# A two-way scan over a normalised feature map: host-side layout, one store per step, and all four samples in one scan

**Profile.** One profiled execution on the slowest core, in us unless ns is written; L12 is line 12 of the kernel. 1 busy time (PEld: TensorE's weight loads), 2 busy tenths in 40 slices (PEclk: granted clock), 3 DMA queues, 4 the chain that ended last, 5 costly groups with the idle time before them and its releaser, 6 DMA issues.

```text
span 426.3 us, 10441 instructions
## 1 busy us (share of the span) xinstructions
PE 370.0 (87%) x3264; PEld 367.7 (86%) x3264; DVE 329.7 (77%) x976; ACT 227.1 (53%) x831; POOL 9.2 (2%) x28
## 2 busy tenths in 40 slices
PE   0015989999999999999999999999999999999920
PEld 0015889999999999999999999999999999999920
DVE  3989588999866666666667899999999999999620
ACT  1001594655566666666666666666666666665510
POOL 0000131000000000000000000000000000000000
PEclk9999999999999999999999999999999999999985
DMA  7999920000000000000000000000000000001989
GB/s 262 434 426 420 415 112 2 1 0 0 1 0 0 0 0 0 0 0 0 0 0 2 2 0 0 0 0 0 0 0 0 0 0 0 0 0 43 413 348 379
DMA packets 5674, 34.73 MB, mean 81 GB/s; under 512 B 1056, under 2 KB 1056, under 8 KB 5152
## 3 DMA queue, kind: packets, MB, share of 16 engines
q1 hardware_dynamic: 4992, 34.60, 19.7%
q10 hardware_dynamic: 672, 0.00, 0.1%
HBM read 22.02 MB, written 12.58 MB: 81 GB/s over the span
## 4 chain that ended last, share of the span: by engine, by line
PE 82%; DMA 7%; ACT 3%; DVE 2%; SPq 1%; issue 1%; POOL 0%; DVEq 0%; POOLq 0%
PE psum L266 80%; DMA state<-in_conv_w 7%; PE psum L247 1%; SPq L216 1%; ACT state L327 1%; ACT above L306 1%; ACT below L308 1%; ACT state L330 1%; DVE bstat L363 0%; PE psum L250 0%; SPq L223 0%; DVE chan L366 0%; ACT scaled L333 0%; POOL inv_root L542 0%; DVE state L400 0%
## 5 line engine op out<-in xcount | busy, mean ns | idle before, releaser
L266 PE MATMUL psum<-state,w_t 128*128 (+1 forms) x3168 | 356.2, 275 | 2.9 <-DVE state L476 2.2
L266 PEld LDWEIGHTS psum<-state,w_t 128*128 128x128 f32 x3168 | 354.9, 192 | 4.3 <-DVE state L476 2.0
L306 ACT ACTIVATE above<-psum,bias 128x128 f32<-128x128 f32 (+1 forms) x396 | 145.2, 367 | 139.1 <-PE psum L266 138.4
L442 DVE TENSOR_TENSOR state<-above,state 128x128 f32 (+3 forms) x376 | 106.3, 285 | 54.3 <-ACT above L306 53.1
L308 ACT ACTIVATE below<-psum,neg_bias 128x128 f32<-128x128 f32 (+1 forms) x396 | 145.4, 367 | 0.0
L449 DVE SCALAR_TENSOR_TENSOR state<-below,neg_slope,state 128x128 f32 (+3 forms) x376 | 121.9, 345 | 6.9
L461 DVE TENSOR_TENSOR xio<-xio,state (+2 forms) x54 | 52.8, 978 | 1.8
L391 DVE TENSOR_SCALAR state<-xio,gstat 128x384 f32<-128x384 f32 (+2 forms) x72 | 35.9, 572 | 0.0
L363 DVE BATCH_NORM_STATS2 bstat<-xio 128x6 f32<-128x512 f32 x42 | 26.1, 680 | 8.1 <-DMA xio<-in_x 8.1
L250 PE MATMUL psum<-ident,xio 128*128 128x128 f32 x8 | 2.2, 433 | 30.5 <-DMA xio<-in_conv_w 30.5
L250 PEld LDWEIGHTS psum<-ident,xio 128*128 128x128 f32 x8 | 1.4, 216 | 30.9 <-issue 25.6
(11 more groups left out here) (28 smaller groups left out, 14.6 us busy)
## 6 DMA issues: line engine op xcount, KB each, us to landing
xio<-in_x SPq DMA_DIRECT2D x16, 768.0 KB, 13.6
out_y<-xio SPq DMA_DIRECT2D x4, 3072.0 KB, 13.5
xio<-in_conv_w SPq DMA_DIRECT2D x2, 2304.0 KB, 22.9
state<-in_conv_w SPq DMA_DIRECT2D x2, 2304.0 KB, 33.0
bias<-in_conv_b ACTq DMA_DIRECT2D x1, 2.0 KB, 5.9
slope<-in_prelu_a ACTq DMA_DIRECT2D x1, 0.5 KB, 8.0
```

Of the source, the lines that this page charges most:

```text
L266: mm = nc.tensor.matmul(psum[:, 4 * par + o, 0:2 * COLS], w_t[:, k, o * P:(o + 1) * P], xs[k], start=k == 0, stop=k == 3)
L306: nc.scalar.activation(above[:, par, o, c], z, ACT.Relu, bias=bias[:, o:o + 1], scale=1.0).then_inc(above_done, 1)
L442: nc.vector.tensor_tensor(sts[o], split(mode, above[:, par, o, c]), sts[o], ALU.add).then_inc(part_done, 1)
```

**Old kernel.**

| what | value |
|---|---|
| time, median of 3 runs | 429.04 us (428.53 to 429.28) |
| profiled execution: span | 426.3 us |
| PE busy | 370.0 us (87%) |
| VectorE busy | 329.7 us (77%) |
| ScalarE busy | 227.1 us (53%) |
| DMA traffic | 34.73 MB: 22.02 MB read, 12.58 MB written |
| DMA rate in the second to fifth fortieth of the span | 434, 426, 420, 415 GB/s |
| same, first fortieth | 262 GB/s |
| same, last four fortieths | 43, 413, 348, 379 GB/s |

**Reference program.**

```python
# x: (4, 512, 32, 48) float32; conv_w: (512, 512, 1, 9), only tap 4 is used
def _gn(v, G=32, eps=1e-05):           # group norm: 16 channels x 32 x 48 per group and sample
    ...
def step(prev, x_i):                   # prev, x_i: (4, 512, 32), one position along W
    y = jnp.einsum('oc,nch->noh', conv_w[:, :, 0, 4], prev) + conv_b[None, :, None]
    y = jnp.where(y >= 0, y, prelu_a * y)
    return y + x_i
# f = _gn(x): forward scan over the 48 positions of W, then a backward scan over its results
out = x + backward(forward(_gn(x)))
```

**Change tried.** The host now lays out the arrays: `x` as partition, sample, position, channel tile, row; the weights as the transposed middle tap alone; the output in the layout of `x`, turned back on the host. On the chip `x` comes in pieces of 16 positions of one sample (the last sample's end in 8, 4 and 4), and statistics are taken piece by piece as they land, ScalarE taking one of the four channel tiles of each 16-position piece. The sums over a group's channels are matmuls with a block matrix of 1/16 in place of transposes on VectorE. All four samples scan together in 94 slots of 128 columns. The first four positions are normalised before the scan, the others between its first steps. Each backward step's output is stored by itself.

```diff
-SKEW = 5
+PIECES = [[16, 16, 16], [16, 16, 16], [16, 16, 16], [16, 16, 8, 4, 4]]
+EARLY = 4
+LATER = 11
+AHEAD = 8
+PER_STEP = 4
...
-            for n in range(NG):
-                load_x(n)
-            w_rows = conv_w.rearrange("(o p) i a b -> o p (i a b)", p=P)
-            for o in range(KT):
-                sp.dma_start(w_raw(o), w_rows[o]).then_inc(w_loaded[o], 16)
-            sp.wait_ge(w_turned, 2)
-            for n in range(NG, N):
-                load_x(n)
...
+            for n in range(N):
+                for i, w0 in enumerate(starts(n)):
+                    steps = slice(w0, w0 + PIECES[n][i])
+                    sp.dma_start(xio[:, n, steps, :, :], x[:, n, steps, :, :]).then_inc(x_loaded[n][i], 16)
+            for k in range(KT):
+                sp.dma_start(w_t[:, k, :], w[k * P:(k + 1) * P, :]).then_inc(w_loaded[k], 16)
+            for i in range(W):
+                step = W - 1 - i
+                sp.wait_ge(out_ready, i + 1)
+                sp.dma_start(out[:, :, step, :, :], xio[:, :, step, :, :]).then_inc(stored, 16)
...
+            for n in range(N):          # TensorE
+                if n == N - 1:
+                    pe.wait_ge(x_loaded[n][1], 16)
+                    for _ in range(WARM_UP):
+                        nc.tensor.matmul(psum[:, 5, 0:P], same_group[:, :], same_group[:, :], start=True, stop=True)
+                pe.wait_ge(chan_done, n + 1)
+                nc.tensor.matmul(gmean[:, n, :], same_group[:, :], chan[:, n, :, 0],
+                                 start=True, stop=True).then_inc(gmean_done, 1)
...
+            for n in range(N):          # VectorE
+                for i in range(len(PIECES[n])):
+                    last = block_stats(n, i)
+                    if n > 0 and i == 0:
+                        deviations(n - 1)
+                    if n > 0 and i == 1:
+                        variance(n - 1)
+                    if n > 0 and i == 2:
+                        dve.wait_ge(rstd_done, n)
+                        dve.wait_ge(mean_kept, n)
+                        for k in range(KT):
+                            normalise(n - 1, k, 0, EARLY)
+                channel_stats(n, last)
+            deviations(N - 1)
+            variance(N - 1)
...
+            normalise_more(0, AHEAD)
...
+            for j in range(beside):     # 14 slots, four pieces of 11 positions x 32 in each
...
+                slot(True)(j, j % 2)
+                normalise_more(AHEAD + j * PER_STEP, AHEAD + (j + 1) * PER_STEP)
...
+            def slot_out(j, par):
+                slot(False)(j, par)
+                add_input(j, target(j, False)).then_inc(out_ready, 1)
```

More of the change, by code:

```diff
@@ L49, in scan_program, with sb @@
+LATER = 11
+AHEAD = 8
+PER_STEP = 4
+WARM_UP = 24
+ORDER = [("part", 0), ("whole", 0), ("part", 1), ("part", 2), ("whole", 1), ("whole", 2), ("part", 3), ("whole", 3)]
+def scan_program(nc, x, w, bias_in, slope_in, out):
+    _, N, W, KT, H = x.shape
+    COLS = N * H
+    FEAT = KT * COLS
+    C = KT * P
+    FWD = W - 1
+    STEPS = 2 * FWD
+    FULL = 512
+    BY_ACT = KT - 1
+    assert KT == 4 and N == 4 and FEAT == FULL
     with ExitStack() as ctx:
-        def sb(name, shape, dt=F32):
-            return ctx.enter_context(nc.sbuf_tensor(name, shape, dt))
+        def sb(name, shape):
+            return ctx.enter_context(nc.sbuf_tensor(name, shape, F32))
@@ L75, in scan_program @@
[L75 to L85, removed]
@@ new lines, in scan_program @@
+        mean = sb("mean", [P, N, KT])
+        rstd = sb("rstd", [P, N, KT])
+        psum = ctx.enter_context(nc.psum_tensor("psum", [P, 8, FULL], F32))
+        gmean = psum[:, 6, 256:256 + N * KT].rearrange("p (n k) -> p n k", n=N)
+        gvar = psum[:, 7, 256:256 + KT]
+        x_loaded = [[sem(f"x_loaded{n}_{i}") for i in range(len(PIECES[n]))] for n in range(N)]
+        w_loaded = [sem(f"w_loaded{k}") for k in range(KT)]
+        small_loaded = sem("small_loaded")
+        counts_set = sem("counts_set")
@@ L103, in scan_program @@
         part_done = sem("part_done")
+        negated = sem("negated")
         state_ready = sem("state_ready")
+        with_input = sem("with_input")
         out_ready = sem("out_ready")
         stored = sem("stored")
[L108 to L116, removed]
@@ L166, in norm_in @@
[L166 to L175, removed]
-        block = ctx.enter_context(nc.Block())
[L179 to L201, removed]
+        SROW, XROW = W * FEAT, N * W * KT * H
         def reg(eng, value, low, high):
@@ L210, in ready, with state_tile, state_step, xio_step @@
             return ap
+        def state_tile(eng, step, o):
+            return bass.AP(state, reg(eng, step * FEAT + o * COLS, 0, SROW - COLS), [[SROW, P], [1, COLS]])
+        def state_step(eng, step):
+            return bass.AP(state, reg(eng, step * FEAT, 0, SROW - FEAT), [[SROW, P], [H, N], [COLS, KT], [1, H]])
+        def xio_step(eng, step):
+            return bass.AP(xio, reg(eng, step * (KT * H), 0, XROW - (N - 1) * W * KT * H - KT * H),
+                           [[XROW, P], [W * KT * H, N], [H, KT], [1, H]])
@@ new lines, in source, with target, loop @@
+        def source(j, forward):
+            return j if forward else j * -1 + STEPS
+        def target(j, forward):
+            return j + 1 if forward else j * -1 + (STEPS - 1)
+        def loop(eng, first, last, body):
+            n = (last - first) // 2
+            if n > 1:
+                with eng.Fori(0, n) as turn:
+                    for u in range(2):
+                        body(turn * 2 + (first + u), (first + u) % 2)
+                first += 2 * n
+            for j in range(first, last):
+                body(j, j % 2)
@@ L212, in _, with starts, x_piece, by_act @@
+        def starts(n):
+            return [sum(PIECES[n][:i]) for i in range(len(PIECES[n]))]
+        def x_piece(n, i, k):
+            w0 = starts(n)[i]
+            return xio[:, n, w0:w0 + PIECES[n][i], k, :]
+        def by_act(n, i, k):
+            return k == BY_ACT and PIECES[n][i] == 16
+        def records(n, k, i):
+            return sum(1 if by_act(n, q, k) else 2 for q in range(i))
+        block = ctx.enter_context(nc.Block())
         @block.sync
         def _(sp):
[L214 to L217, removed]
@@ L232, in _ @@
-            sp.wait_ge(out_ready, 1)
[L233 to L237, removed]
-            sp.wait_ge(stored, 16 * N)
+            for n in range(N):
[4 more added lines that the diff above has]
+                sp.dma_start(w_t[:, k, :], w[k * P:(k + 1) * P, :]).then_inc(w_loaded[k], 16)
@@ L240, in _ @@
+            for i in range(W):
+                step = W - 1 - i
+                sp.wait_ge(out_ready, i + 1)
+                sp.dma_start(out[:, :, step, :, :], xio[:, :, step, :, :]).then_inc(stored, 16)
+            sp.wait_ge(stored, 16 * W)
         @block.tensor
         def _(pe):
[L243 to L245 removed]
+            pe.wait_ge(group_made, 1)
+            for n in range(N):
+                if n == N - 1:
+                    pe.wait_ge(x_loaded[n][1], 16)
@@ L246, in _ @@
                     for _ in range(WARM_UP):
-                        nc.tensor.matmul(psum[:, KT, 0:P], ident[:, :], ident[:, :], start=True, stop=True)
-                pe.wait_ge(w_loaded[o], 16)
-                for k in range(KT):
-                    t = nc.tensor.transpose(psum[:, o, k * P:(k + 1) * P], w_raw_block(o, k), ident[:, :])
-                t.then_inc(w_turned, 1)
-            pe.wait_ge(w_ready, KT)
-            pe.wait_ge(norm_a, 1)
-            def slot(phase):
+                        nc.tensor.matmul(psum[:, 5, 0:P], same_group[:, :], same_group[:, :], start=True, stop=True)
@@ L256, in body, with slot @@
+            def slot(forward):
                 def body(j, par):
-                    mode, wa, wb, gap = positions(j, phase, back=1)
-                    xs = [ready(pe, moving(pe, mode, wa, wb, gap, k)) for k in range(KT)]
-                    before = [reg(pe, j * 4 + (k - 3), 1, 4 * LAST) for k in range(KT)]
+                    xs = [ready(pe, state_tile(pe, source(j, forward), k)) for k in range(KT)]
+                    before = [reg(pe, j * 4 + (k - 3), 1, 4 * STEPS) for k in range(KT)]
@@ L270, in slot @@
                 return body
-            slot("lead")(0, 0)
-            loop(pe, 1, SKEW, slot("lead"))
-            for _ in range(KEEP_UP):
-                nc.tensor.matmul(psum[:, 4 * (SKEW % 2), 0:P], ident[:, :], ident[:, :], start=True, stop=True)
-            pe.wait_ge(norm_b, 1)
-            slot("both forward")(SKEW, SKEW % 2)
-            loop(pe, SKEW + 1, FWD + 1, slot("both forward"))
-            for j in range(FWD + 1, FWD + SKEW + 1):
-                slot("turn")(j, j % 2)
-            loop(pe, FWD + SKEW + 1, STEPS, slot("both backward"))
-            loop(pe, STEPS, LAST, slot("drain"))
+            pe.wait_ge(first_done, 1)
+            slot(True)(0, 0)
+            loop(pe, 1, FWD, slot(True))
```

(259 more changed lines are left out.)

223 lines of the change are left out of this document (64 added, 159 removed).

**After the run.** Run time went down by 9.1%.

| what | before | after |
|---|---|---|
| time, median | 429.06 us (428.53 to 429.28) | 390.21 us (389.68 to 390.88) |
| ratio, with 95% interval | | 0.9095 (0.9082 to 0.9108) |
| profiled execution: its time, span | span 426.3 us | 390.33 us, span 388.6 us |
| first slot that all four samples share | 70.49 us | 43.91 us |
| from there to the end of TensorE's last product | 337.3 us (to 407.75) | 339.7 us (to 383.59) |

A forecast was written before the change was run, and what follows sets the result against it. TensorE was taken to bound the scan. Start 42 + scan 337 + normalising 2 + last tile and add 1.5 + last store 3 = 385.5 us of span; with 2.7 us to measured time, 388 us, range 382 to 399.

The forecast's parts named there:

- the step from span to time: After the span's end: 2.7 us between span and measured time, taking 385.5 us of span to 388 us.
- The scan stays what it was: The 94 slots shared by all four samples keep the same work in each and cost 337 us again.
- The start: Everything ahead of the shared slots: the scan starts near 42 us, 28 us earlier than before.
- VectorE's last statistics: Before the scan: VectorE lags the loads a little and is put near 39 us.
- the last group sums and the first normalising add about 3 us: Between VectorE's statistics near 39 us and the scan's start near 42 us: about 3 us.
- Normalising beside the scan: Beside the first 14 slots, four pieces of 352 elements each: up to 12 us lost, taken as 2 us.
- The tail: After the 94 slots: 1.5 us for the last tile and add.
- The last store: After the last add: only 0.26 MB is left to store, about 3 us instead of 17 us for 6.3 MB.
- The way to a slower kernel: Small stores of 512-byte rows needing 4.8 us each, not under 1: some 444 us measured; chance of slower 0.02.

**Why the prediction was right, and the steps of it that missed.**

The main cause of the 38.85 us is that the work around an unchanged scan became shorter: in the profiles 26.6 us went ahead of the slots that all four samples share, and 13.6 us behind them, while the slots cost 2.4 us more. The time forecast was 388 us (382 to 399); 390.21 us was measured. The mechanism held; three terms were too small by 3.1 us in all, and the step from span to time was 1.0 us too large.

- **The scan stays what it was.** The forecast held the 94 slots that all four samples share at 337 us, plus 2 us for normalising beside them. From the first product to the last they took 339.7 us, against 337.3 before. A steady slot is 3.57 us before and after, and TensorE is never idle in it.
- **The start: about 42 us was forecast, 43.91 us came.** VectorE's last statistics were forecast for 39 us and came at 38.91; that 39 was an estimate without a sum behind it, so the closeness is partly luck. The step that failed is "the last group sums and the first normalising add about 3 us": they took 5.0 us. The first group sum stood 1.45 us behind the warm-up products on TensorE, which the forecast had left out, and GpSimd's power took 1.01 us for four columns against 0.71 for two. Both are read from the trace; no run took the warm-up away.
- **What bought the start.** Two parts were separated by runs. With the transposed middle tap loaded in place of all nine in the kernel before, which also spares it the transposes on the chip, the time fell by 4.6 us, to 424.5: TensorE's first products came 15.3 us earlier and then it waited 10.5 us for VectorE. Putting off three quarters of the first two samples' normalising as well took another 10.4 us, to 414.05. The last 10.8 us, between that kernel's shared start at 54.70 us and 43.91 us, is what remains for the slots that the first two samples ran alone, replaced by statistics that follow the loads and by a joint scan; it was read as a difference and not run alone, so what each piece of it is worth stays open. In starts of the shared slots the three are 70.49 to 66.55, 66.55 to 54.70 and 54.70 to 43.91 us. In the new kernel, 26 instead of 4 positions normalised ahead of the scan moved the start by 3.45 us and the time by 3.7: VectorE's early work still moves it, through the warm-up products, which stand behind the third sample's sums on TensorE and ahead of the last sample's.
- **Normalising beside the scan: 2 us forecast, 2.4 us more than before measured, for partly other reasons.** By the starts of the products in the trace (32 records a slot) the first slot took 5.30 us instead of 3.57: after 2.37 us without work TensorE began the scan at 1.2 GHz for some 3.3 us, half of which is lost. The thirteen slots behind it, beside which VectorE normalises, took 3.66 us each, 1.1 us more in all, and the one where VectorE's loop begins took 4.25, 0.7 us more. The 94 slots of before held 1.4 us of such losses themselves, as the other two samples were normalised beside eleven of them. So the size of this term came out by luck: the half clock and the slow slot were not forecast.
- **The tail: 1.5 us forecast for the last tile and the add, 2.0 us measured.** From TensorE's last product to the end of the last add it was 1.58 us before (407.75 to 409.33), where only two samples' 64 columns were left, and 2.03 us after (383.59 to 385.62). With 128 columns each instruction on the last tile is longer, ScalarE's 0.37 us instead of 0.31, and VectorE finishes two other tiles first.
- **The last store: 3 us forecast, 3.0 us measured.** No row gave the 3 us; by size alone it would have been 0.7 us (17 us x 0.26/6.3 MB), so this was an estimate that came true. With 6.3 MB held back to the end the time rose by 13.2 us, to 403.4. The way to a slower kernel, 4.8 us for each small store, did not come: they land in 2.6 us each, beside the scan, and the slot is 3.56 us with or without them.
- **From span to measured time** 2.7 us were forecast; the profiled execution shows 1.7 us (390.33 against 388.6). The 2.7 set the span of one execution against the median of others; where the same execution of the kernel before gave both, they lay 1.9 to 2.1 us apart (428.36 against 426.4, 429.82 against 427.9).

**What to carry to other kernels.**

When a serial loop fills one engine, look at what stands before its first full slot and behind its last, and ask which engine's queue releases it: here weights that let the first products start 15 us earlier gave 4.6 us until VectorE's normalising was moved out of their way, and the same load is worth 12.7 us where VectorE is done early. Work that the loop needs only later belongs into the idle part of its slots, and output that is finished early should leave early. Warm-up products must not stand in the queue ahead of the product that everything waits for: here they held it for 1.45 us and yet did not spare the first slot the half clock. That they should end right before the work is what the two kernels suggest; no run moved them. The arrays are laid out on the host now, and the host's time is not in the measured one.

**What the runs showed of the hardware.**

- TensorE's granted clock fell to 0.50 (1.2 GHz) as the scan began, after 2.37 us without a product; 24 warm-up products had ended 3.4 us before it. It was 1.00 (2.4 GHz) again from 48 us. In the kernel before, TensorE had been idle for 0.7 us ahead of the scan's first products at 45.71 us, and the granted clock was 1.00 from 46 to 48 us. The Trainium skill's page "TensorE: Matmul & The Clock Gate", section on the HAM clock gate, names these two levels, and the trace agrees with both.
- The records of the warm-up products came 0.21 us apart until 37.1 us and 0.11 us apart from there, as in the steady slot, though the granted clock reads 1.00 in both stretches (the rows from 34 and from 38 us).
- Normalising costs by the way it is read: with a stride of 48 elements 0.61 us for 384 elements; read in runs of 32 adjacent elements, 0.64 us each for 832, four in a row.
- Stores with rows of 512 bytes moved 75 GB/s at a DMA share of 0.25 beside a TensorE that was never idle, and changed the mean slot by no more than 0.01 us.
